# Layer-1 gathers of a two-layer graph attention kernel: four key buffers in the adjacency's space, and 23 gathers issued ahead of the path's flag

## The edit

Layer 1 gathers into four key buffers instead of two. They and a ring of five shared blocks lie in the space of the adjacency's two buffers, which nothing reads after the last tile's edges are taken. The counts for the flag move to a part of that space that the buffers leave free.

Twenty-three gathers of layer 1 are issued before the flag is read: three ring blocks, and for tiles 0 and 1 the two spilled blocks and the primary slots 6 to 13. They wait for the last adjacency tile to be taken and for the stores of tiles 0 to 61. Their indices are a copy, clamped to the last row of tile 61, that VectorE writes once in layer 0. Slots 0 to 5 of these two tiles follow behind the flag and the last stores. Two operations on VectorE ahead of the flag count unclamped indices beyond that row, so that the dense path is taken if there are any; the dense path waits for the early gathers. Tile t waits for the sum of tile t - 4. In the part of the diff that is left out, `keys[:, b, ...]` becomes `keys2[:, t % DEEP, ...]` in layer 1's products and sums.

```diff
--- before.py
+++ after.py
@@ -43,7 +43,10 @@
 GATHERS = PRIMARY + OWN + 1
 CHAIN = GATHERS - 1
 CHAIN_AT = 5
-RING = 4
+RING = 5
+DEEP = 4
+LATE_ROWS = 6
+AHEAD = 2
 KEEP = 8
 EXTRA = 8
 FOLD = 8
@@ -144,6 +147,7 @@
         over = sb("over", [P, 1])
         shift = sb("shift", [P, 2, BLOCKS])
         idx_last = sb("idx_last", [P, 1], U32)
+        pre_idx = sb("pre_idx", [P, AHEAD + 1, GATHERS], U32)
         src_all = sb("src_all", [P, TILES, H])
         edge_sum = sb("edge_sum", [P, TILES])
         first_sum = sb("first_sum", [P, 4])
@@ -171,8 +175,12 @@
         adj_row = adj_sb[:, 0, :]
         masked_row = adj_sb[:, 0, :].bitcast(F32)
         key_row = adj_sb[:, 1, :].bitcast(F32)
-        bad = key_row[:, 0:4 * TILES].rearrange("p (k t) -> p k t", t=TILES)
-        ring_keys = weighed[:, 0:5, :].rearrange("p a d -> p (a d)")[:, 0:RING * ROW].rearrange("p (g r) -> p g r", g=RING)
+        adj_words = adj_sb[:, :, :].rearrange("p a n -> p (a n)").bitcast(F32)
+        KEYS2 = DEEP * (PRIMARY + OWN) * ROW
+        keys2 = adj_words[:, 0:KEYS2].rearrange("p (b s r) -> p b s r", b=DEEP, r=ROW)
+        ring_keys = adj_words[:, KEYS2:KEYS2 + RING * ROW].rearrange("p (g r) -> p g r", g=RING)
+        list_masks = key_row[:, 1024:1024 + TILES * SLOTS]
+        bad = key_row[:, 4096:4096 + 5 * TILES].rearrange("p (k t) -> p k t", t=TILES)
         chain_weighed = weighed[:, 5:9, :].rearrange("p (b c) d -> p b c d", b=2)
         blocks = weighed[:, 0:4, :]
         turned_sb = weighed[:, 4:8, :]
@@ -214,8 +222,9 @@
         T = {n: sem("second_" + n) for n in ("map_ready mapT_ready mapT_copied spread_ready back_ready e_ready "
                                              "prob_ready prob_spread pf_ready weighted y_ready low_ready exp_ready "
                                              "var_ready rstd_ready out_ready").split()}
-        gathered2 = [sem("second_gathered0"), sem("second_gathered1")]
-        spill_gathered2 = [sem("second_spill_gathered0"), sem("second_spill_gathered1")]
+        gathered2 = [sem(f"second_gathered{k}") for k in range(DEEP)]
+        spill_gathered2 = [sem(f"second_spill_gathered{k}") for k in range(DEEP)]
+        pre_idx_ready = sem("pre_idx_ready")
         last_weighed = sem("last_weighed")
         chain_in = [sem("chain_in0"), sem("chain_in1")]
         ring_in = [sem(f"ring_in{k}") for k in range(RING)]
@@ -251,6 +260,11 @@
 
 
         def dense_loads(sp):
+            for k in range(AHEAD):
+                sp.wait_ge(gathered2[k], 16 * (PRIMARY - LATE_ROWS))
+                sp.wait_ge(spill_gathered2[k], 16 * OWN)
+            for k in range(AHEAD + 1):
+                sp.wait_ge(ring_in[k], 16)
             sp.dma_start(x_sb[:, :, :], ks.rearrange("(t p) d -> p t d", p=P)).then_inc(D0["values_in"], 16)
             with sp.Fori(0, TILES) as t:
                 sp.wait_ge(D0["pass_done"], t + 1)
@@ -564,38 +578,57 @@
             pool.sem_inc(settled, 1)
             chain(TILES, 0, idx_last[:, :])
 
+            kept = wh_dram[0:(TILES - 2) * P, :]
+
+            def ring(t, idx, rows):
+                pool.indirect_dma_start(
+                    out=ring_keys[:, t % RING, :], out_offset=None, in_=rows,
+                    in_offset=bass.IndirectOffsetOnAxis(ap=idx, axis=0)
+                ).then_inc(ring_in[t % RING], 16)
+
+            def own2(t, idx, rows):
+                for s in range(PRIMARY, PRIMARY + OWN):
+                    pool.indirect_dma_start(
+                        out=keys2[:, t % DEEP, s, :], out_offset=None, in_=rows,
+                        in_offset=bass.IndirectOffsetOnAxis(ap=idx[:, t, s:s + 1], axis=0)
+                    ).then_inc(spill_gathered2[t % DEEP], 16)
+
+            def primary2(t, idx, rows, lo, hi):
+                for s in range(lo, hi):
+                    pool.indirect_dma_start(
+                        out=keys2[:, t % DEEP, s, :], out_offset=None, in_=rows,
+                        in_offset=bass.IndirectOffsetOnAxis(ap=idx[:, t, s:s + 1], axis=0)
+                    ).then_inc(gathered2[t % DEEP], 16)
+
+            pool.wait_ge(pre_idx_ready, 1)
+            pool.wait_ge(hit_ready, TILES)
+            for b in range(2):
+                pool.wait_ge(stored[b], 16 * (TILES // 2 - 1))
+            pool.sem_inc(settled, 1)
+            ring(0, pre_idx[:, 0, CHAIN:CHAIN + 1], kept)
+            for t in range(AHEAD):
+                ring(t + 1, pre_idx[:, t + 1, CHAIN:CHAIN + 1], kept)
+                own2(t, pre_idx, kept)
+                primary2(t, pre_idx, kept, LATE_ROWS, PRIMARY)
+
             with pool.If(sparse(pool) == 0):
 
                 for b in range(2):
                     pool.wait_ge(stored[b], 16 * (TILES // 2))
-                pool.wait_ge(y_ready, TILES)
-
-                def ring(t, idx):
-                    pool.indirect_dma_start(
-                        out=ring_keys[:, t % RING, :], out_offset=None, in_=wh_dram,
-                        in_offset=bass.IndirectOffsetOnAxis(ap=idx, axis=0)
-                    ).then_inc(ring_in[t % RING], 16)
-
-                def gather2(t, half, b):
-                    if t >= 2:
-                        pool.wait_ge(T["y_ready"], t - 1)
-                    pool.sem_inc(settled, 1)
-                    if t == 0:
-                        ring(0, idx_all[:, 0, CHAIN:CHAIN + 1])
-                    ring(t + 1, idx_all[:, t + 1, CHAIN:CHAIN + 1] if t < TILES - 1 else idx_last[:, :])
-                    for s in range(PRIMARY, PRIMARY + OWN):
-                        pool.indirect_dma_start(
-                            out=keys[:, b, s, :], out_offset=None, in_=wh_dram,
-                            in_offset=bass.IndirectOffsetOnAxis(ap=idx_all[:, t, s:s + 1], axis=0)
-                        ).then_inc(spill_gathered2[b], 16)
-                    for s in range(PRIMARY):
-                        pool.indirect_dma_start(
-                            out=keys[:, b, s, :], out_offset=None, in_=wh_dram,
-                            in_offset=bass.IndirectOffsetOnAxis(ap=idx_all[:, t, s:s + 1], axis=0)
-                        ).then_inc(gathered2[b], 16)
-
-                for t in range(TILES):
-                    gather2(t, t // 2, t % 2)
+                pool.sem_inc(settled, 1)
+                for t in range(AHEAD):
+                    primary2(t, idx_all, wh_dram, 0, LATE_ROWS)
+
+                def gather2(t):
+                    if t >= DEEP:
+                        pool.wait_ge(T["y_ready"], t - DEEP + 1)
+                        pool.sem_inc(settled, 1)
+                    ring(t + 1, idx_all[:, t + 1, CHAIN:CHAIN + 1] if t < TILES - 1 else idx_last[:, :], wh_dram)
+                    own2(t, idx_all, wh_dram)
+                    primary2(t, idx_all, wh_dram, 0, PRIMARY)
+
+                for t in range(AHEAD, TILES):
+                    gather2(t)
             with pool.Else():
                 pool.wait_ge(flag_ready, 1)
 
@@ -1097,6 +1130,9 @@
             sort_codes(1)
             spill_idx(*of(0), lambda s: None)
             for t in range(TILES + 1):
+                if t == DEEP:
+                    nc.vector.tensor_scalar(pre_idx[:, :, :], idx_all[:, 0:AHEAD + 1, :], float((TILES - 2) * P - 1), None,
+                                            ALU.min).then_inc(pre_idx_ready, 1)
                 turn(t)
 
             restart_chain()
@@ -1105,12 +1141,15 @@
             link(nc.vector.tensor_reduce(edge_sum[:, 0:1], first_sum[:, :], AX, ALU.add))
             link(nc.vector.tensor_scalar(bad[:, 0, :], neg_all[:, :, 0], -1.0, None, ALU.is_lt))
             link(nc.vector.tensor_scalar(bad[:, 1, :], end_all[:, :, 3], float(BLOCKS * P), None, ALU.is_gt))
-            link(nc.vector.tensor_scalar(masked_row[:, 0:TILES * SLOTS], neg_all[:, :, :].rearrange("p t s -> p (t s)"),
+            link(nc.vector.tensor_scalar(list_masks, neg_all[:, :, :].rearrange("p t s -> p (t s)"),
                                          -1.0, None, ALU.is_gt))
-            link(nc.vector.tensor_reduce(bad[:, 3, :], masked_row[:, 0:TILES * SLOTS].rearrange(
-                "p (t s) -> p t s", s=SLOTS), AX, ALU.add))
-            link(nc.vector.tensor_tensor(bad[:, 2, :], bad[:, 3, :], edge_sum[:, :], ALU.not_equal))
-            link(nc.vector.tensor_reduce(bad_n[:, :], bad[:, 0:3, :].rearrange("p k t -> p (k t)"), AX, ALU.add))
+            link(nc.vector.tensor_reduce(bad[:, 4, :], list_masks.rearrange("p (t s) -> p t s", s=SLOTS), AX, ALU.add))
+            link(nc.vector.tensor_tensor(bad[:, 2, :], bad[:, 4, :], edge_sum[:, :], ALU.not_equal))
+            link(nc.vector.memset(bad[:, 3, :], 0.0))
+            late = bad[:, 3, 0:(AHEAD + 1) * (GATHERS - LATE_ROWS)].rearrange("p (t s) -> p t s", t=AHEAD + 1)
+            link(nc.vector.tensor_scalar(late, idx_all[:, 0:AHEAD + 1, LATE_ROWS:GATHERS], float((TILES - 2) * P - 1), None,
+                                         ALU.is_gt))
```

(43 more changed lines are left out.)

## What the kernel has to compute

```python
def _L0_gnn_ref(qs, ks, adj):                       # layer 0
    scores = jax.nn.leaky_relu(jnp.einsum('nd,md->nm', qs, ks), negative_slope=0.2)
    scores = jnp.where(adj > 0, scores, -9.0e15)
    return jnp.einsum('nm,md->nd', jax.nn.softmax(scores, axis=1), ks)

def _L1_gnn_ref(h, adj, W, a):                      # layer 1, H = 4 heads of D = 32
    Wh = (h @ W).reshape(N, H, D)
    s_src = jnp.einsum('nhd,hd->nh', Wh, a[0, :, :D])
    s_dst = jnp.einsum('nhd,hd->nh', Wh, a[0, :, D:])
    e = s_src[:, None, :] + s_dst[None, :, :]
    e = jnp.where(e >= 0, e, 0.2 * e)
    e = jnp.where(adj[:, :, None] > 0, e, -9.0e15)
    h_prime = jnp.einsum('ijh,jhd->ihd', jax.nn.softmax(e, axis=1), Wh)
    return jax.nn.elu(h_prime.reshape(N, H * D))

x = _layernorm(x + _L0_gnn_ref(x, L0_gnn_ks, adj))
x = _layernorm(x + _L1_gnn_ref(x, adj, L1_gnn_W, L1_gnn_a))
```

## Where the time went without the edit

| | |
|---|---|
| time, median of 3 | 2864.23 us |
| the profiled execution, its time / its span | 2868.14 / 2866.4 us |
| busy: PE, DVE, ACT, POOL | 1834.2, 1838.6, 1055.0, 2090.2 us |
| POOL's share of the chain that ended last | 41% |
| layer 0 gathers, L549, x896 | 860.7 us busy, 961 ns each |
| layer 1 gathers, L592, x896 | 857.1 us busy, 957 ns each |
| VectorE's idle time before L1147, the first use of layer 1's primary rows | 563.0 us, for the DMA of those rows |

### Its profile

One profiled execution on the slowest core, in us unless ns is written; L12 is line 12 of the kernel. 1 busy time (PEld: TensorE's weight loads), 2 busy tenths in 40 slices (PEclk: granted clock), 3 DMA queues, 4 the chain that ended last, 5 costly groups with the idle time before them and its releaser, 6 DMA issues.

```text
span 2866.4 us, 39993 instructions
## 1 busy us (share of the span) xinstructions
PE 1834.2 (64%) x10050; PEld 1578.9 (55%) x10050; DVE 1838.6 (64%) x10856; ACT 1055.0 (37%) x2247; POOL 2090.2 (73%) x2187
## 2 busy tenths in 40 slices
PE   4788888888888888888744444444444444444444
PEld 2666667776677667667634444444444444444444
DVE  5788888878878887888734455455455455455454
ACT  4566666666666666666420000000000000000000
POOL 3777777777777777777747777777777777777775
PEclk7777877777777877777756666666666666666666
DMA  8766776767667767766212222222222222222222
GB/s 311 263 241 243 255 256 241 252 247 260 233 250 255 254 237 261 251 245 245 75 35 57 57 58 57 56 58 57 57 57 57 57 58 56 57 58 57 57 58 46
DMA packets 116554, 428.79 MB, mean 150 GB/s; under 512 B 40032, under 2 KB 64864, under 8 KB 99712
## 3 DMA queue, kind: packets, MB, share of 16 engines
q1 hardware_dynamic: 46656, 281.37, 26.1%
q0 software_dynamic: 69696, 145.11, 20.4%
HBM read 417.79 MB, written 8.52 MB: 149 GB/s over the span
## 4 chain that ended last, share of the span: by engine, by line
POOL 41%; issue 19%; DVE 17%; DMA 11%; PE 6%; ACT 5%; DVEq 0%; POOLq 0%; SPq 0%; ACTq 0%
POOL keys L592 22%; POOL keys L549 12%; DMA keys<-in_L_gnn_ks_dram,idx_all 8%; PE ps_y L1462 3%; POOL keys L587 3%; ACT weighed L669 2%; DVE prod L973 2%; DMA keys<-wh_rows,idx_all 2%; POOL keys L556 2%; POOL weighed L574 2%; DMA adj_sb<-in_adj_dram 1%; DVE cand L810 1%; DVE keys L1167 1%; DVE prod L991 1%; PE ps_score L1316 1%
## 5 line engine op out<-in xcount | busy, mean ns | idle before, releaser
L549 POOL DMA_INDIRECT keys<-in_L_gnn_ks_dram,idx_all x896 | 860.7, 961 | 305.7 <-issue 267.3
L592 POOL DMA_INDIRECT keys<-wh_rows,idx_all x896 | 857.1, 957 | 273.1 <-issue 266.4
L1462 PE MATMUL ps_y<-keys,ident 128*128 128x128 f32 x1764 | 350.2, 388 | 325.2 <-DVE weighed L1197 325.2
L1462 PEld LDWEIGHTS ps_y<-keys,ident 128*128 128x128 f32 x1764 | 338.0, 299 | 341.2 <-DVE weighed L1197 341.2
L610 ACT ACTIVATE hit<-adj_sb 128x8192 bf16<-128x8192 int32 x63 | 442.4, 7022 | 27.2 <-DMA adj_sb<-in_adj_dram 27.2
L1437 PE MATMUL ps_score<-prob,to_spill 128*128 128x104 f32 x512 | 130.3, 435 | 427.9 <-ACT prob L718 427.9
L1147 DVE TENSOR_TENSOR e<-keys,src_all 128x56 f32<-128x56 f32 x64 | 16.0, 250 | 563.0 <-DMA keys<-wh_rows,idx_all 563.0
L1437 PEld LDWEIGHTS ps_score<-prob,to_spill 128*128 128x128 f32 x512 | 114.0, 328 | 438.9 <-ACT prob L718 438.9
L1364 PE MATMUL ps_y<-weighed,ident 128*128 128x128 f32 x1764 | 322.2, 365 | 4.9 <-ACT weighed L675 4.9
L1364 PEld LDWEIGHTS ps_y<-weighed,ident 128*128 128x128 f32 x1764 | 310.9, 277 | 22.6 <-ACT weighed L675 22.0
L714 ACT ACTIVATE to_row<-ps_toT 128x512 f32<-128x512 f32 x64 | 38.2, 597 | 749.4 <-PE ps_toT L1351 749.4
(11 more groups left out here) (173 smaller groups left out, 3796.8 us busy)
## 6 DMA issues: line engine op xcount, KB each, us to landing
adj_sb<-in_adj_dram SPq DMA_DIRECT2D x126, 2048.0 KB
keys<-in_L_gnn_ks_dram,idx_all POOLq DMA_INDIRECT x1088
keys<-wh_rows,idx_all POOLq DMA_INDIRECT x1024, 2.6
wh_rows<-wh_sb SPq DMA_DIRECT2D x64, 66.0 KB
adj_sb<-in_adj_dram SPq DMA_DIRECT2D x4, 1024.0 KB, 9.6
x_sb<-in_x_dram SPq DMA_DIRECT2D x64, 64.0 KB
out_dram<-x SPq DMA_DIRECT2D x64, 64.0 KB, 1.9
weighed<-wh_rows,idx_all POOLq DMA_INDIRECT x64, 2.7
```

Of the source, the lines that this page charges most:

```text
L549: pool.indirect_dma_start(out=keys[:, b, s, 0:D], out_offset=None, in_=ks, in_offset=bass.IndirectOffsetOnAxis(ap=idx_all[:, t, s:s + 1], ...
L592: pool.indirect_dma_start(out=keys[:, b, s, :], out_offset=None, in_=wh_dram, in_offset=bass.IndirectOffsetOnAxis(ap=idx_all[:, t, s:s + 1 ...
L1462: mm(ps_y[:, 0:D], ident[:, :], keys[:, b, s, 0:D], start=(s == 0), stop=False)
```

## On the chip

Run time went down by 0.95%.

The changed kernel takes 2838.94 us (median of 4 runs, 2837.63 to 2840.07); the kernel before took 2865.46 us in the same comparison (4 runs, 2862.25 to 2871.17). The ratio is 0.9905 with a 95% interval of 0.9893 to 0.9918: faster by 26.5 us of the medians. The profiled execution has a span of 2838.1 us against 2866.4 us.

The account below looks back on a forecast made before the run. GpSimd's gather queue was taken to bound the second layer; 29.0 us removed at the hand-over less 1.2 given back is 27.8 us, so 2864.2 - 27.8 = 2836.4 us, predicted as 2836.5 us, range 2832 to 2841.

Parts of the forecast that it names:

- What bounds layer 1: Second layer: GpSimd's queue of gathers bounds the kernel, 1.262 us per gather, while VectorE's L1147 waits 563.0 us for rows.
- The main cause: Hand-over between layers: 23 early gathers fill the 29.75 us idle hole, removing 23 x 1.262 = 29.0 us.
- the step that failed: Second layer's steady state: four buffers instead of two take nothing off, as the wait they relax does not bind.
- What is given back: Hand-over: the remainder starts near 1475 instead of 1473.8, so 1.2 us of the gain is given back.
- the flag's read and branch: Hand-over: hidden before, they now stand behind the early gathers and cost some 0.5 to 1 us (estimate).
- two added VectorE operations: Ahead of the flag: two small operations push the last tile's store back by about 0.5 us.
- The tail: End of the kernel: the stretch behind the last gather stays as it was.
- The strongest way to the other side: Adjacency's space: a conflict slows 1066 gathers by 0.04 us each, costing 43 us, time near 2879 us; chance of slower 0.02.

## Review

### Why the prediction was right, and where it was not

**What bounds layer 1: right.** The prediction said that GpSimd's queue of gathers bounds layer 1 at 1.262 us each, with VectorE waiting for rows. After the change it is again 1.262 us (1344.5 us for 1065 gathers), and VectorE still waits 532.7 us before its first use of the primary rows (563.0 before).

**The main cause: right, and shown.** The gain is the idle stretch between the layers. Before, GpSimd stood still for 29.75 us between its last layer-0 gather and its first layer-1 gather, until the last tile's store had landed. The change fills it with 23 gathers that need only rows already stored: 23 x 1.262 = 29.0 us of queue work that no longer stand behind the store. With the four buffers kept and the early gathers taken out, the idle stretch came back (28.95 us) and the kernel took 2866.6 us beside 2865.4 us for the kernel before: the buffers alone give nothing. With 15 early gathers 10.21 us of the stretch stayed idle. With 34 the kernel took 2836.6 us, no clear difference to the 2838.9 us with 23, since nothing was left to fill.

**What the deeper buffers are for: the step that failed.** The prediction said that four buffers instead of two take nothing off, because the wait that they relax does not bind, and gave them no term. That was read from the kernel before, and holds for it and for the steady state. It does not hold once the gathers are early. With the same 23 early gathers and two buffers the kernel took 2846.6 us, 7.6 us more than with four, and the trace shows GpSimd waiting once, for 9.47 us, until tile 0's sum was done. Tiles 0 and 1 still need their six late rows each, so tile 0's sum comes 23.3 us after the queue's restart, while the queue has just 12 gathers, 15 us, before it wants tile 0's buffer again. Before the change it had 35 gathers, 44 us, and the sum was done after 37.7 us. The total came right because the change brought both parts together, and that is luck: the buffers were in the change, not in the reasoning. For the early gathers alone the same reasoning gives the same 2836.4 us, some 10 us below the 2846.6 us measured.

**What is given back: the right kind, one term not there and one too small.** The prediction gave back 1.2 us: 0.5 to 1 us for the flag's read and branch standing behind the early gathers, an estimate without a row behind it, and about 0.5 us for two added VectorE operations that delay the last store. The first gather behind the flag came 1475.56 - 1473.83 = 1.7 us later. The flag's read and branch cost nothing that shows: with two buffers and with 34 early gathers, where the last store had landed well before the queue reached the branch, the next gather followed after the usual 0.30 us. What set the moment was the last store, as before the change. The last of its completions came at 1474.77 against 1473.03, and the gather started 0.8 us behind it in both. Of these 1.74 us, 1.06 are the later copy of the last `wh` rows. From the layer norm of the tile before (L1064, 1449.55; before the change 1449.38) to this copy it was 22.48 us against 21.59 us, so 0.89 us arose there, 0.37 us of it in the two added operations. The other 0.68 us lie between the copy and the store's last completion, 2.74 us against 2.06 us. They are no effect of the early gathers that the runs can show: with the buffers moved and nothing early it was 2.75 us.

**The tail: nearly right.** It was taken as unchanged. From the end of the last gather (2819.82 + 0.94 = 2820.76) to the end of the span it was 2838.1 - 2820.8 = 17.3 us, before 2866.4 - 2848.3 = 18.1. VectorE's L1186 took up the last rows 2822.49 - 2820.76 = 1.7 us after that gather, before 2850.92 - 2848.26 = 2.7.

By these terms the sum is 29.0 - 1.7 + 0.8 = 28.1 us, and the spans differ by 28.3 us. The medians differ by 26.5 us, and the interval of the ratio, worked out on 2865.46 us, allows 23.5 to 30.7.

**The strongest way to the other side** was that gathers into the adjacency's space are slower each. With the buffers moved and nothing early, the gathers of the primary slots took 958 ns against 957 ns, and the whole kernel 2866.6 us against 2865.4 us. No such conflict shows.

### What to carry to other kernels

When one queue bounds two stages and stands idle between them, look for the part of the second stage that depends only on old results, and issue just as much of it as fills the idle stretch; the stretch is the ceiling. Work out the buffers for the order after the change, not before: taking work out from between two uses of a buffer shortens the time that the consumer has, so a wait that never bound can bind right behind the hand-over. And where the first stage's length varies by as much as the effect that is looked for, compare the stretch behind a fixed event in the traces as well as the times.

### What the runs showed of the hardware

A gather's time on GpSimd is not free of VectorE. Timeline of the changed kernel, VectorE and GpSimd together:

```profile
1457.28 0.94 POOL L598 DMA_INDIRECT adj_sb<-wh_rows,pre_idx  x1 [0.30 <-issue]
1457.82 0.43 DVE L1142 TENSOR_SCALAR adj_sb<-neg_all 128x64 f32<-128x64 bf16 x1
1458.53 1.64 POOL L598 DMA_INDIRECT adj_sb<-wh_rows,pre_idx  x1 [0.30 <-issue]
1458.53 1.52 DVE L1144 TENSOR_SCALAR adj_sb<-neg_all 128x2560 f32<-128x2560 bf16 x1
1460.09 2.82 DVE L1146 TENSOR_REDUCE adj_sb<-adj_sb 128x64 f32<-128x2560 f32 x1
```

The gather at 1458.53 took 1.64 us instead of 0.94 and ended 0.12 us after the 1.52 us tensor_scalar; the gathers that lie beside the 2.82 us reduce took 0.94 us. In the kernel with two buffers and the same early gathers the clash was longer:

```profile
1457.14 1.49 DVE L1144 TENSOR_SCALAR adj_sb<-neg_all 128x2560 f32<-128x2560 bf16 x1
1457.39 2.06 POOL L598 DMA_INDIRECT adj_sb<-wh_rows,pre_idx  x1 [0.30 <-issue]
```

That gather began 0.25 us into the operation and took 2.06 us, ending 0.82 us after it. With 15 and with 34 early gathers the one that began together with this operation took 1.64 us again. A delay the other way shows as well: the 128x64 tensor_scalar of L1142 began 0.54 us into a gather, took 0.43 us and ended 0.03 us after it, where the same operation took 0.22 us in the kernel before, with no gather beside it. The Trainium skill, in "SBUF — State Buffer", section "Who interferes with whom", says that tensor_scalar can enter a mode in which VectorE holds the ports that it shares with GpSimd for the whole instruction, and that a tensor_reduce on trn2 never contends. The trace agrees in both: 1.64 and 2.06 us beside the tensor_scalar, 0.94 us beside the reduce. No run here took the operation away, so the port itself is not shown. Before the change no gather stood in that place. The 0.7 us did not lengthen the changed kernel, as the queue was free 0.4 us before the last store let it go on, 0.1 us more than the usual gap.

In four traces GpSimd's queue stood waiting for the last store, and it went on 0.8 us after the last of the store's completions. It was 0.80 us in the kernel before (1473.03 to 1473.83), with the buffers alone (1471.32 to 1472.12) and with 15 early gathers (1466.12 to 1466.92), and 0.79 us in the changed kernel (1474.77 to 1475.56).

The other surprise was how much the length of layer 0 varies: 8.5 us between the earliest and the latest start of its last gather, in six executions of six kernels. Each kernel was profiled once, so how much of it is the spread of one kernel is open; the times of one kernel differ by up to 10.8 us (2857.03 to 2867.84 with the buffers alone). What makes it vary was not looked into.
